# The first norm and the first experts in one block, the router's weights split behind the norm, and the up weights' squares on GpSimd

## The chip, the cores and the metric

One Trainium2 chip, eight cores, one launch. Each core computes the layers over one of the two sequences of 1024 tokens (four cores a sequence) and stores the last layer's output for two of the eight tiles of 128 tokens. The metric is the device time in microseconds of the slowest core.

## What is computed

Activations are tokens by 256 in f32. Six layers follow one another, each with a residual:

```python
x = x + 0.5 * _L0_ffn_ref(_layernorm(x), gate_w, gate_b, w1, w2, w3, sw1, sw2, sw3)
x = x + _L0_attn_ref(_layernorm(x), wq, bq, wk, bk, wv, bv, wo, bo)
x = x + 0.5 * _L0_ffn_ref(_layernorm(x), ...)
x = x + 0.5 * _L1_ffn_ref(_layernorm(x), w_gate_up, w_proj)
x = x + _L1_attn_ref(_layernorm(x), ...)
x = x + 0.5 * _L1_ffn_ref(_layernorm(x), w_gate_up, w_proj)
```

The change lies in the first of them. With xt the normalized tokens:

```python
scores = jnp.sqrt(jax.nn.softplus(xt @ gate_w.T))          # 8 experts
_, idx = jax.lax.top_k(scores + gate_b, 2)
cw = einsum(weights of the two chosen, one_hot(idx))
h = silu(xt @ w1[e].T) * (xt @ w3[e].T) * cw[:, e]         # 176 wide, each expert
y = sum_e h @ w2[e].T + shared expert
```

## The kernel before

All eight experts and the shared one are laid side by side, 1584 hidden columns padded to 13 pieces of 128 (JC). The 1024 tokens go in two halves of 512 (NCH), so the experts take 26 steps. Each f32 activation is kept as two f16 parts, high (XH) and low (XL), and each matmul is done for both.

`first_norm` (L163) is a block of its own. SyncE issues half of x, two norm constants (neghalf, identf), then `loads`: w1 and w3, sel and w2. ScalarE issues the other half of x, gate_w and six gate constants (identb, group, ones, triangle, iota, gate_b, in this order). VectorE takes the statistics of half 0, splits the router's weights into three bf16 parts (`split_gate`, L305: five small operations, each waiting for the one before), takes those of half 1, normalizes both halves and subtracts for the low parts (L229). GpSimd raises the variance to the power of -0.5 (L239), PE transposes (L250), ScalarE makes the high parts (L261). VectorE's last instruction is `dve.wait_ge(k.gate_loaded, 16 * k.n_gate)`: all six gate constants. All engines meet at the block's end.

`experts` (L615) is the next block. SyncE issues `late`: w_gate_up (2 MB) first, then some thirty transfers for later layers. Each other engine has a program with an order written out by hand:

- PE: the router's scores (bank 5), the matmul that sums the gate's squares (L723, behind a wait for VectorE's), then for each step s: `up(s)` with w1 and w3 into two banks, at s = 3 (NORMS) also the norms of the weights' columns (L578, from the squares W2), `down(s - 7)`, `combine(s - 5)` (LEAD is 5, LAG is 2), and work of later layers that hangs beside the steps.
- VectorE: gate squares (L818, L819), softplus (L362 on), the square of w1 (L789), the choice of two experts, with products 0 to 5 between, the bound of the hidden scale (`hs.bound`), `hs.power`, which gives the scale and its inverse, then per step `product`, `low`, `hidden`.
- ScalarE: the square of w3's first half (L752), the router's functions, silu (L766) of each step, w3's second square at step 2; `high` (L748); from step 5 on the scaling of w2's piece by the inverse scale (L775), whose first waits for `hs.ready`; beside it the casts of w_gate_up (L893 to L896) for a later layer.
- GpSimd: the root for the hidden scale (L598), and later layers' work.

Of the kernel before, what the change touches and what calls it, by code (L numbers as in the profile page):

```python
# [8 lines left out]
P = 128  # L9
# [5 lines left out]
D = 256  # L15
KD = D // P
TT = TOK // P

CH = 512
NCH = TOK // CH  # L20
TPC = CH // P
# [4 lines left out]
LEAD = 5  # L26
# [39 lines left out]
LN_EPS = 1e-5  # L66
# [96 lines left out]
def first_norm(k, X, PS, identf, neghalf, XH, XL, loads, route):  # L163

    nc = k.nc
    with ExitStack() as ctx:
        stats = k.stats[:, 0:TT, :]
        w = [k.sb(ctx, f"ln_w{i}", [P, TT], F32) for i in range(7)]
        mean, dif, m2, d2, v1, var, rstd = w
        XN = k.sb(ctx, "ln_xn", [P, 2, TPC, D], F32)  # L170
        stat_done = k.sem("stat_done")
        var_ready = k.sem("var_ready")
        rstd_ready = k.sem("rstd_ready")
        xn_ready = k.sem("xn_ready")
        xt_ready = k.sem("xt_ready")
        hi_ready = k.sem("hi_ready")
        evacuated = k.sem("evacuated")
        with nc.Block() as block:

            @block.sync  # L180
            def _(sp):
                k.load_sync(sp)
                for dst, src, loaded in loads:
                    sp.dma_start(dst, src).then_inc(loaded, 16)

            @block.vector
            def _(dve):
                def tokens(n):
                    dve.wait_ge(k.x_loaded[n], 32)
                    for t in range(TPC * n, TPC * (n + 1)):  # L190
                        token_stats(dve, stats, X, t, stat_done)

                def variance(n):
                    mean, dif, m2, d2, v1, var, _ = (t[:, TPC * n:TPC * (n + 1)] for t in w)
                    st, before = stats[:, TPC * n:TPC * (n + 1), :], (TPC + 6) * n + TPC
                    dve.wait_ge(stat_done, before)
                    dve.tensor_tensor(mean, st[:, :, 1], st[:, :, 4], ALU.add).then_inc(stat_done, 1)
                    dve.tensor_tensor(dif, st[:, :, 1], st[:, :, 4], ALU.subtract).then_inc(stat_done, 1)
                    dve.tensor_tensor(m2, st[:, :, 2], st[:, :, 5], ALU.add).then_inc(stat_done, 1)
                    dve.wait_ge(stat_done, before + 3)  # L200
                    dve.tensor_scalar(mean, mean, 0.5, None, ALU.mult).then_inc(stat_done, 1)
                    dve.tensor_tensor(d2, dif, dif, ALU.mult).then_inc(stat_done, 1)
                    dve.tensor_scalar(v1, m2, 1.0 / D, LN_EPS, ALU.mult, ALU.add).then_inc(stat_done, 1)
                    dve.wait_ge(stat_done, before + 6)
                    dve.scalar_tensor_tensor(out=var, in0=d2, scalar=0.25, in1=v1, op0=ALU.mult, op1=ALU.add).then_inc(var_ready, 1)

                tokens(0)
                variance(0)
                route.split_gate(dve)
                tokens(1)  # L210
                variance(1)

                def normalize(n):
                    dve.wait_ge(rstd_ready, n + 1)
                    if n >= 2:
                        dve.wait_ge(xt_ready, KD * (n - 1))
                    for j in range(TPC):
                        t = TPC * n + j
                        dve.tensor_scalar(XN[:, n % 2, j, :], X[:, t, :], mean[:, t:t + 1], rstd[:, t:t + 1],
                                          ALU.subtract, ALU.mult).then_inc(xn_ready, 1)  # L220

                normalize(0)
                for n in range(NCH):
                    if n + 1 < NCH:
                        normalize(n + 1)
                    chunk = slice(n * CH, (n + 1) * CH)
                    for d in range(KD):
                        dve.wait_ge(hi_ready, KD * n + d + 1)
                        dve.tensor_tensor(XL[:, d, chunk], PS[:, KD * (n % 2) + d, 0:CH], XH[:, d, chunk],  # L229
                                          ALU.subtract).then_inc(evacuated, 1)  # L230
                dve.wait_ge(k.gate_loaded, 16 * k.n_gate)

            @block.gpsimd
            def _(pool):
                pool.wait_ge(k.norm_loaded, 16 * k.n_norm)
                for n in range(NCH):
                    half = slice(TPC * n, TPC * (n + 1))
                    pool.wait_ge(var_ready, n + 1)
                    pool.tensor_tensor(rstd[:, half], var[:, half], neghalf[:, 0:TPC], ALU.pow).then_inc(rstd_ready, 1)  # L239

            @block.tensor
            def _(pe):
                pe.wait_ge(k.norm_loaded, 16 * k.n_norm)
                for n in range(NCH):
                    pe.wait_ge(xn_ready, TPC * (n + 1))
                    if n >= 2:
                        pe.wait_ge(evacuated, KD * (n - 1))
                    for d in range(KD):
                        for j in range(TPC):
                            mm = pe.transpose(PS[:, KD * (n % 2) + d, j * P:(j + 1) * P],  # L250
                                              XN[:, n % 2, j, d * P:(d + 1) * P], identf[:, :])
                        mm.then_inc(xt_ready, 1)

            @block.scalar
            def _(act):
                k.load_scalar(act)
                for n in range(NCH):
                    chunk = slice(n * CH, (n + 1) * CH)
                    for d in range(KD):
                        act.wait_ge(xt_ready, KD * n + d + 1)  # L260
                        act.activation(XH[:, d, chunk], PS[:, KD * (n % 2) + d, 0:CH],  # L261
                                       ACT.Copy).then_inc(hi_ready, 1)

class Route:
# [59 lines left out]
    def scores(self, pe, XH, XL, n=None):  # L325
        sel, _, _ = self.part(n)
        for t in range(sel.start, sel.stop):
            for s, src in enumerate((XH, XL)):
                for d in range(KD):
                    mm = pe.matmul(self.G2[:, t * PARTS * E:(t + 1) * PARTS * E], src[:, d, t * P:(t + 1) * P],  # L330
                                   self.gate[:, d, :, :], start=(s == 0 and d == 0), stop=(s == 1 and d == 1))
        mm.then_inc(self.scores_ready, 1)
# [282 lines left out]
def experts(k, X, PS, XH, XL, W, C, stat_done, beside, route, CWT, squared=None, late=()):  # L615
# [11 lines left out]
    with ExitStack() as ctx:  # L627
# [36 lines left out]
        with nc.Block() as block:  # L664

            if late:
                @block.sync
                def _(sp):
                    for dst, src, loaded in late:
                        sp.dma_start(dst, src).then_inc(loaded, 16)  # L670

            @block.gpsimd
            def _(pool):
                if squared is not None:
                    hs.root(pool, C["neghalf"])
                for s in range(STEPS + LEAD):
                    beside.run("pool", s, pool)

            @block.tensor
            def _(pe):  # L680
# [62 lines left out]
            def _(act):  # L743
# [6 lines left out]
                def square(d):  # L750
                    W2, squares_ready = squared
                    act.activation(W2[:, 1, d, :], W["w3"][:, d, :], ACT.Square).then_inc(squares_ready, 1)  # L752
# [27 lines left out]
            def _(dve):  # L780
# [35 lines left out]

                if squared is not None:
# [2166 lines left out]
def moe_layer(k, X, PS, C, W, XH, XL, norm, beside, loads, late):  # L2984

    with ExitStack() as ctx:
# [4 lines left out]
        first_norm(k, X, PS, C["identf"], C["neghalf"], XH, XL, loads, route)  # L2991
        experts(k, X, PS, XH, XL, W, C, norm.stat_done, beside, route, CWT, (W2, squares_ready), late)
# [255 lines left out]
```

## Time and profile before

| | us |
|---|---|
| median of 3 runs | 575.88 (575.67 to 576.11) |
| the profiled execution | 578.17 |
| its span (slowest core, 6) | 576.4 |
| spans of the other cores | 570.2 to 573.8 |
| busy: PE, VectorE (DVE), ScalarE (ACT), GpSimd (POOL) | 509.2, 428.3, 356.8, 185.7 |

The profile is of one execution, on core 6. Times in it count from the start of the span. PE is TensorE's matmuls, PEld its weight loads, DVE is VectorE, ACT ScalarE, POOL GpSimd, SP SyncE; a name with a q behind it is an engine's sequencer, as where it issues a DMA. The sum for the change is made against the profiled execution and then carried to the median.

### The profile page before, as it was taken

To read this page: it belongs to the slowest core of one execution; us is meant where nothing else is said; L and a number is where in the kernel's file an instruction comes from. 1 tells how busy PE (TensorE), PEld (TensorE's weight loads), DVE (VectorE), ACT (ScalarE), POOL (GpSimd) and SP (SyncE) were. 2 spreads that over 40 slices of the span, in tenths; PEclk is the share of its full clock that TensorE was granted. 3 is DMA by queue.
4 is the path that set the end of the run, shared out by engine and by line. 5 is a ranking of instruction groups with operands and counts; after the bars stand their busy time and mean duration, and the time that the engine had idled before them with its cause. 6 is when DMAs were issued, how large, how long until landed. Compare 5 with 4: busy or idle time off the path is not lost. (4 is left out here: it accounts for less than half of the span.)

```text
span 576.4 us, 10280 instructions; the slowest of 8 cores (570.2 to 576.4 us)
## 1 busy us (share of the span) xinstructions
PE 509.2 (88%) x3814; PEld 250.1 (43%) x3814; DVE 428.3 (74%) x921; ACT 356.8 (62%) x528; POOL 185.7 (32%) x224
## 2 busy tenths in 40 slices
PE   0789999878899899999999998999987997999965
PEld 0435655441312223323323354654564554846544
DVE  4677888666898799999997637879876675664244
ACT  0657774431647587887887885673454866766724
POOL 1010102210037676776564520016602544200004
PEclk9999999995759799999999999999999999999979
DMA  7690000023310000000000000000004300000000
GB/s 215 204 289 5 1 1 1 1 52 90 94 48 1 1 1 2 1 1 2 2 2 3 1 1 1 1 1 1 1 1 103 135 1 0 1 1 2 3 0 18
DMA packets 16288, 18.63 MB, mean 32 GB/s; under 512 B 7992, under 2 KB 13784, under 8 KB 15984
## 3 DMA queue, kind: packets, MB, share of 16 engines
q1 hardware_dynamic: 14688, 17.26, 10.0%
q10 hardware_dynamic: 1552, 0.73, 0.5%
q8 instruction: 30, 0.49, 0.4%
q14 instruction: 18, 0.15, 0.1%
HBM read 16.34 MB, written 1.57 MB: 31 GB/s over the span
## 5 line engine op out<-in xcount | busy, mean ns | idle before, releaser
L1749 DVE TENSOR_REDUCE maxima<-banks 128x1 f32<-128x512 f32 x256 | 159.2, 680 | 17.5 <-PE banks L1585 16.5
L1721 ACT ACTIVATE pt<-banks 128x1024 f32<-128x1024 f32 x128 | 129.0, 1025 | 40.9 <-PE banks L1607 37.0
L1585 PE MATMUL banks<-k_stack,q_stack 48*128 48x512 f16 x256 | 89.8, 428 | 3.9 <-DVE maxima L1749 3.0
L1622 PE MATMUL banks<-pt,v_aug 128*32 128x256 f32 x1024 | 82.1, 402 | 0.0
L1607 PE MATMUL banks<-q_stack,k_stack 58*128 58x512 f16 x256 | 71.6, 403 | 0.0
L1585 PEld LDWEIGHTS banks<-k_stack,q_stack 48*128 48x128 f16 x256 | 21.0, 95 | 72.0 <-DVE maxima L1749 48.8
L1798 POOL TENSOR_TENSOR pt<-pt,own 128x512 f32<-128x512 f32 x32 | 40.7, 1279 | 23.6 <-ACT pt L1721 23.6
L691 PE MATMUL banks<-x_high,w 128*128 128x512 f16 x104 | 40.4, 389 | 1.0 <-DVE moe_s L785 0.8
L2064 PE MATMUL banks<-x_high,w 128*128 128x512 f16 x104 | 39.5, 379 | 1.2 <-DVE w_gate_up L2156 1.2
L691 PE MATMUL banks<-x_low,w 128*128 128x512 f16 x104 | 40.3, 387 | 0.0
L2064 PE MATMUL banks<-x_low,w 128*128 128x512 f16 x104 | 39.4, 379 | 0.0
L1622 PEld LDWEIGHTS banks<-pt,v_aug 128*32 128x32 f32 x1024 | 21.7, 110 | 40.6 <-issue 29.6
L995 PE MATMUL banks<-x_high,wq_ternary 128*128 128x512 f16 (+1 forms) x88 | 30.6, 357 | 2.6 <-DVE ff_h L1107 1.6
L1068 POOL TENSOR_TENSOR ff_ss<-ff_ss,ff_sq 128x512 f32<-128x512 f32 (+1 forms) x21 | 24.6, 1171 | 24.2 <-ACT ff_sq L1040 24.1
L995 PE MATMUL banks<-x_low,wq_ternary 128*128 128x512 f16 (+1 forms) x88 | 30.5, 357 | 0.0
L2124 ACT ACTIVATE w_gate_up<-banks 128x512 f32<-128x512 f32 x26 | 15.5, 595 | 24.0 <-PE banks L2064 23.8
L2084 PE MATMUL banks<-w,q_scale 128*128 128x256 bf16 x208 | 27.1, 273 | 3.7 <-DVE q_scale L2160 2.2
L1107 DVE SCALAR_TENSOR_TENSOR ff_h<-banks,ffn_scale,ff_s 128x512 f32<-128x512 f32 (+1 forms) x22 | 14.4, 653 | 20.1 <-PE banks L995 13.4
L713 PE MATMUL banks<-w,moe_h_halves 128*128 128x256 bf16 x208 | 27.1, 273 | 1.9 <-DVE moe_h_halves L793 1.5
L785 DVE TENSOR_TENSOR moe_s<-banks,moe_s 128x512 f32<-128x512 f32 x26 | 17.9, 687 | 12.0 <-ACT moe_s L766 11.4
L2156 DVE TENSOR_TENSOR w_gate_up<-banks,w_gate_up 128x512 f32<-128x512 f32 x26 | 17.9, 687 | 11.3 <-ACT w_gate_up L2124 7.8
L1018 PE MATMUL banks<-wq_ternary,ff_h_halves 128*128 128x256 bf16 x160 | 21.6, 273 | 4.4 <-DVE ff_h_halves L1077 2.8
(402 smaller groups left out, 1004.0 us busy)
## 6 DMA issues: line engine op xcount, KB each, us to landing
w<-in_w SPq DMA_DIRECT2D x3, 832.0 KB, 13.5
w_gate_up<-in_w_gate_up SPq DMA_DIRECT2D x1, 2048.0 KB, 10.3
v_aug<-in_zeros SPq DMA_DIRECT2D x4, 512.0 KB, 6.3
q_stack<-qk_parts SPq DMA_DIRECT2D x18, 64.0 KB, 2.2
w_proj<-in_w_proj SPq DMA_DIRECT2D x1, 1024.0 KB, 9.6
q_stack<-in_zeros SPq DMA_DIRECT2D x2, 512.0 KB, 7.6
k_stack<-qk_parts SPq DMA_DIRECT2D x12, 48.0 KB, 2.0
x<-in_x ACTq DMA_DIRECT2D x2, 256.0 KB, 6.1
```

Source lines behind the costliest of these rows:

```text
L691: mm = pe.matmul(PS[:, bank, :], w[:, d, cols], src[:, d, n * CH:(n + 1) * CH], start=(d == 0 and q == 0), stop=(d == 1 and q == 1))
L713: mm = pe.matmul(Y[:, j, :], HP[:, b, part, j * P:(j + 1) * P], W["w2"][:, c, :], start=(c == 0 and part == 0 and j % 2 == 0), stop=(c == ...
L995: mm = pe.matmul(PS[:, bank, 0:CH], GU[:, d, cols_at(off + c * P, P)], src[:, d, n * CH:(n + 1) * CH], start=(d == 0 and q == 0), stop=(d ...
L1068: pool.tensor_tensor(SS[:, n % 2, :], SS[:, n % 2, :], SQ[:, b, :], ALU.add).then_inc(ss_ready, 1)
L1585: pe.matmul(PS[:, bank["max", a], :], QS[rows, pair, half * CH + i * P:half * CH + (i + 1) * P], KS[rows, pair // 2, kh * CH:(kh + 1) * CH ...
L1607: pe.matmul(PS[:, 2 * j + e, :], KS[rows, unit, s * P:(s + 1) * P], QS[rows, 2 * unit + j, half * CH:(half + 1) * CH], start=True, stop=Tr ...
L1622: mm = pe.matmul(PO[32 * g:32 * g + 32, cols], VA[:, ev % NKV, key_tile(r), :], PT[:, r % PT_BUF, g, cols], start=(st == 0 and piece == 0) ...
L1721: act.activation(PT[:, r % PT_BUF, 2 * j:2 * j + 2, :], PS[:, 2 * j:2 * j + 2, :], ACT.Exp).then_inc(exp_done, 1)
L1749: dve.tensor_reduce(M[:, p, e * TPC + i:e * TPC + i + 1, kh], PS[:, bank["max", a], :], X_AX, ALU.max).then_inc(max_done, 1)
L1798: pool.tensor_tensor(tile, tile, L["own"][:, :].unsqueeze(1).broadcast_to([P, GRP, P]), ALU.mult).then_inc(own_masked, 1)
L2064: mm = pe.matmul(PS[:, bank, :], w[:, d, cols], src[:, d, n * CH:(n + 1) * CH], start=(d == 0 and q == 0), stop=(d == 1 and q == 1))
L2084: mm = pe.matmul(Y[:, j, :], HP[:, b, part, j * P:(j + 1) * P], W["w2"][:, c, :], start=(c == 0 and part == 0 and j % 2 == 0), stop=(c == ...
```

## The change

The first norm's programs are no longer a block but five functions that the experts' block calls ahead of its own work on each engine, so no engine waits for the others between the two. SyncE thus goes on from `loads` to `late`. The power's exponent is set on GpSimd, not loaded. `split_gate` moves behind the second half's normalization, ahead of the low parts. The scores take each half of the tokens when its low parts are there. The squares of w3 go to GpSimd, behind the norm's powers and the wait for w1 and w3. w2's scaling comes one step later on ScalarE, from step 6 on, behind `high`. The wait for the gate constants stays VectorE's last instruction of the norm's part.

```diff
-def first_norm(k, X, PS, identf, neghalf, XH, XL, loads, route):
+def first_norm(k, ctx, X, PS, identf, XH, XL, loads, route):
...
+    def sync(sp):
+        k.load_sync(sp)
+        for dst, src, loaded in loads:
+            sp.dma_start(dst, src).then_inc(loaded, 16)
...
+        tokens(0)
+        variance(0)
+        tokens(1)
+        variance(1)
...
+        normalize(0)
+        for n in range(NCH):
+            if n + 1 < NCH:
+                normalize(n + 1)
                 route.split_gate(dve)
...
+        dve.wait_ge(k.gate_loaded, 16 * k.n_gate)
+
+    def gpsimd(pool):
+        pool.memset(exponent[:, :], -0.5).then_inc(exponent_set, 1)
+        pool.wait_ge(exponent_set, 1)
+        for n in range(NCH):
+            half = slice(TPC * n, TPC * (n + 1))
+            pool.wait_ge(var_ready, n + 1)
+            pool.tensor_tensor(rstd[:, half], var[:, half], exponent[:, :], ALU.pow).then_inc(rstd_ready, 1)
+        pool.wait_ge(k.norm_loaded, 16 * k.n_norm)
...
+    return Engines(tensor, scalar, vector, gpsimd, sync, evacuated)
...
+            if ready is not None and t % TPC == 0:
+                pe.wait_ge(ready, KD * (t // TPC + 1))
...
+            @block.sync
+            def _(sp):
+                head.sync(sp)
+                for dst, src, loaded in late:
+                    sp.dma_start(dst, src).then_inc(loaded, 16)
 
             @block.gpsimd
             def _(pool):
+                head.gpsimd(pool)
+                W2, squares_ready = squared
+                pool.wait_ge(k.experts_loaded, 32)
+                for d in range(KD):
+                    pool.tensor_tensor(W2[:, 1, d, :], W["w3"][:, d, :], W["w3"][:, d, :], ALU.mult).then_inc(squares_ready, 1)
...
-                if squared is not None:
-                    pe.wait_ge(route.gate_ready, 1)
-                route.scores(pe, XH, XL)
+                head.tensor(pe)
+                pe.wait_ge(route.gate_ready, 1)
+                route.scores(pe, XH, XL, ready=head.added)
...
-                if squared is not None:
-                    act.wait_ge(k.experts_loaded, 32)
-                    square(0)
+                head.scalar(act)
                 for s in range(STEPS + LEAD):
                     if s == 0:
                         route.functions(act)
-                    if s == 2 and squared is not None:
-                        square(1)
...
-                    if LEAD <= s < LEAD + JC and squared is not None:
-                        c = s - LEAD
+                    if LEAD < s <= LEAD + JC and squared is not None:
+                        c = s - LEAD - 1
...
+                head.vector(dve)
```

## Rows read from the trace of the kernel before

**Rows 1.** The page: span and busy times of the engines.

```profile
span 576.4 us, 10280 instructions; the slowest of 8 cores (570.2 to 576.4 us)
...
PE 509.2 (88%) x3814; PEld 250.1 (43%) x3814; DVE 428.3 (74%) x921; ACT 356.8 (62%) x528; POOL 185.7 (32%) x224
```

**Rows 2.** Timeline to 21 us: start, length, engine, line, output<-input, [idle before, releaser].

```profile
4.41 0.53 SPq L184 DMA_DIRECT2D w<-in_w  x1
...
5.30 1.08 ACTq L139 DMA_DIRECT2D gate_b<-in_gate_b  x1
...
18.51 0.69 DVE L229 TENSOR_TENSOR x_low<-banks,x_high 128x512 f16<-128x512 f32 x1 [0.16 <-ACT x_high L261]
...
20.98 0.33 SPq L670 DMA_DIRECT2D w_gate_up<-in_w_gate_up  x1
...
21.02 0.17 DVE L818 TENSOR_TENSOR gate_squares<-gate_w 128x16 f32<-128x16 f32 x1 [1.82 <-PEq L178]
```

**Rows 3.** DMA issues: size, median us to landing; whole stretch, 3.4:3.8 and 4.42:4.9.

```profile
w_gate_up<-in_w_gate_up SPq DMA_DIRECT2D x1, 2048.0 KB, 10.3
...
gate_b<-in_gate_b ACTq DMA_DIRECT2D x1, 32.0 KB, 15.2
...
w<-in_w SPq DMA_DIRECT2D x1, 832.0 KB, 13.5
...
w<-in_w SPq DMA_DIRECT2D x1, 832.0 KB, 15.7
```

**Rows 4.** DMA queues in 10:16, 16:20, 23:30: packets, MB, share of 16 engines.

```profile
DMA packets 644, 1.64 MB, mean 273 GB/s; under 512 B 271, under 2 KB 358, under 8 KB 644
...
q1 hardware_dynamic: 322, 1.57, 82.7%
q10 hardware_dynamic: 322, 0.06, 6.7%
...
q1 hardware_dynamic: 155, 0.77, 46.2%
q10 hardware_dynamic: 339, 0.09, 9.4%
...
DMA packets 127, 2.07 MB, mean 296 GB/s; under 512 B 0, under 2 KB 0, under 8 KB 0
```

**Rows 5.** Groups by line: shapes xcount, busy us, mean ns, idle before and releasers.

```profile
L920 POOL TENSOR_TENSOR w_gate_up<-w_gate_up 128x512 bf16<-128x512 bf16 x8 | 9.3, 1158 | 0.0
...
L752 ACT ACTIVATE weight_squares<-w 128x1664 bf16<-128x1664 bf16 x2 | 3.2, 1591 | 2.5 <-PEq L178 2.5
```

**Rows 6.** Timeline: first up matmuls and the router's chain.

```profile
22.07 0.36 DVE L362 TENSOR_REDUCE rt_sc<-banks 128x64 f32<-128x192 f32 x1 [0.66 <-PE banks L330]
...
22.68 0.63 PE L691 MATMUL banks<-x_low,w 128*128 128x512 f16 x1
```

**Rows 7.** Timeline: VectorE and GpSimd at once, later in the kernel.

```profile
311.44 0.69 DVE L911 SCALAR_TENSOR_TENSOR w_proj<-q_scale,w_proj 128x512 bf16<-128x512 bf16 x1
...
314.68 1.16 POOL L926 TENSOR_TENSOR w_proj<-w_proj,wq_ternary 128x512 bf16<-128x512 bf16 x1
...
315.04 1.34 DVE L911 SCALAR_TENSOR_TENSOR w_proj<-q_scale,w_proj 128x512 bf16<-128x512 bf16 x1
```

**Rows 8.** Timeline of the restart; then busy times (x instructions) of two stretches.

```profile
39.65 0.51 ACT L775 ACTIVATE w<-w,moe_inverse 128x256 bf16<-128x256 bf16 x1 [2.92 <-DVE moe_inverse L612]
...
41.40 0.39 PE L903 MATMUL banks<-w_gate_up,group 128*128 128x512 bf16 x1 [0.61 <-ACT w_gate_up L895]
...
42.38 0.69 DVE L785 TENSOR_TENSOR moe_s<-banks,moe_s 128x512 f32<-128x512 f32 x1 [2.04 <-ACT moe_s L766]
...
43.72 1.05 PE L713 MATMUL banks<-w,moe_h_halves 128*128 128x256 bf16 x8 [0.21 <-DVE moe_h_halves L793]
...
27.00:37.00 10.00, 8.95 (x93) 4.47 (x91) 8.80 (x30) 5.59 (x8) 2.47 (x2) 1.00 0.97 283
47.00:60.00 13.00, 13.00 (x81) 8.11 (x79) 9.18 (x15) 9.83 (x20) 0.00 (x0) 1.00 0.01 2
```

More of the change, by code:

```diff
@@ L160, in token_stats @@
                         X[:, cols_at(t, 1), :].rearrange("p t d -> p (t d)")).then_inc(done, 1)
-def first_norm(k, X, PS, identf, neghalf, XH, XL, loads, route):
[L165 to L208, printed above, removed]
-                route.split_gate(dve)
[L210 to L262, printed above, removed]
@@ new lines, in first_norm, with vector, tokens, variance @@
+def first_norm(k, ctx, X, PS, identf, XH, XL, loads, route):
+    stats = k.stats[:, 0:TT, :]
+    w = [k.sb(ctx, f"ln_w{i}", [P, TT], F32) for i in range(7)]
+    mean, dif, m2, d2, v1, var, rstd = w
+    XN = k.sb(ctx, "ln_xn", [P, 2, TPC, D], F32)
+    exponent = k.sb(ctx, "ln_exponent", [P, TPC], F32)
+    exponent_set = k.sem("exponent_set")
+    stat_done = k.sem("stat_done")
+    var_ready = k.sem("var_ready")
+    rstd_ready = k.sem("rstd_ready")
+    xn_ready = k.sem("xn_ready")
+    xt_ready = k.sem("xt_ready")
+    hi_ready = k.sem("hi_ready")
+    evacuated = k.sem("evacuated")
+    def sync(sp):
+        k.load_sync(sp)
+        for dst, src, loaded in loads:
+            sp.dma_start(dst, src).then_inc(loaded, 16)
+    def vector(dve):
+        def tokens(n):
+            dve.wait_ge(k.x_loaded[n], 32)
+            for t in range(TPC * n, TPC * (n + 1)):
+                token_stats(dve, stats, X, t, stat_done)
+        def variance(n):
+            mean, dif, m2, d2, v1, var, _ = (t[:, TPC * n:TPC * (n + 1)] for t in w)
+            st, before = stats[:, TPC * n:TPC * (n + 1), :], (TPC + 6) * n + TPC
+            dve.wait_ge(stat_done, before)
+            dve.tensor_tensor(mean, st[:, :, 1], st[:, :, 4], ALU.add).then_inc(stat_done, 1)
+            dve.tensor_tensor(dif, st[:, :, 1], st[:, :, 4], ALU.subtract).then_inc(stat_done, 1)
+            dve.tensor_tensor(m2, st[:, :, 2], st[:, :, 5], ALU.add).then_inc(stat_done, 1)
+            dve.wait_ge(stat_done, before + 3)
+            dve.tensor_scalar(mean, mean, 0.5, None, ALU.mult).then_inc(stat_done, 1)
+            dve.tensor_tensor(d2, dif, dif, ALU.mult).then_inc(stat_done, 1)
+            dve.tensor_scalar(v1, m2, 1.0 / D, LN_EPS, ALU.mult, ALU.add).then_inc(stat_done, 1)
+            dve.wait_ge(stat_done, before + 6)
+            dve.scalar_tensor_tensor(out=var, in0=d2, scalar=0.25, in1=v1, op0=ALU.mult, op1=ALU.add).then_inc(var_ready, 1)
+        tokens(0)
+        variance(0)
+        tokens(1)
+        variance(1)
+        def normalize(n):
+            dve.wait_ge(rstd_ready, n + 1)
+            if n >= 2:
+                dve.wait_ge(xt_ready, KD * (n - 1))
+            for j in range(TPC):
+                t = TPC * n + j
+                dve.tensor_scalar(XN[:, n % 2, j, :], X[:, t, :], mean[:, t:t + 1], rstd[:, t:t + 1],
+                                  ALU.subtract, ALU.mult).then_inc(xn_ready, 1)
+        normalize(0)
+        for n in range(NCH):
+            if n + 1 < NCH:
+                normalize(n + 1)
+                route.split_gate(dve)
+            chunk = slice(n * CH, (n + 1) * CH)
+            for d in range(KD):
+                dve.wait_ge(hi_ready, KD * n + d + 1)
+                dve.tensor_tensor(XL[:, d, chunk], PS[:, KD * (n % 2) + d, 0:CH], XH[:, d, chunk],
+                                  ALU.subtract).then_inc(evacuated, 1)
+        dve.wait_ge(k.gate_loaded, 16 * k.n_gate)
[7 more added lines that the diff above has]
+        pool.wait_ge(k.norm_loaded, 16 * k.n_norm)
+    def tensor(pe):
+        pe.wait_ge(k.norm_loaded, 16 * k.n_norm)
+        for n in range(NCH):
+            pe.wait_ge(xn_ready, TPC * (n + 1))
+            if n >= 2:
+                pe.wait_ge(evacuated, KD * (n - 1))
+            for d in range(KD):
+                for j in range(TPC):
+                    mm = pe.transpose(PS[:, KD * (n % 2) + d, j * P:(j + 1) * P],
+                                      XN[:, n % 2, j, d * P:(d + 1) * P], identf[:, :])
+                mm.then_inc(xt_ready, 1)
+    def scalar(act):
+        k.load_scalar(act)
+        for n in range(NCH):
+            chunk = slice(n * CH, (n + 1) * CH)
+            for d in range(KD):
+                act.wait_ge(xt_ready, KD * n + d + 1)
+                act.activation(XH[:, d, chunk], PS[:, KD * (n % 2) + d, 0:CH],
+                               ACT.Copy).then_inc(hi_ready, 1)
+    return Engines(tensor, scalar, vector, gpsimd, sync, evacuated)
@@ L323, in fields, with scores @@
         return {name: t[:, sel, :] for name, t in self.T.items()}
-    def scores(self, pe, XH, XL, n=None):
+    def scores(self, pe, XH, XL, n=None, ready=None):
         sel, _, _ = self.part(n)
         for t in range(sel.start, sel.stop):
+            if ready is not None and t % TPC == 0:
+                pe.wait_ge(ready, KD * (t // TPC + 1))
             for s, src in enumerate((XH, XL)):
@@ L612, in power, with experts @@
         dve.reciprocal(self.inverse[:, :], self.scale[:, :]).then_inc(self.ready, 1)
-def experts(k, X, PS, XH, XL, W, C, stat_done, beside, route, CWT, squared=None, late=()):
+def experts(k, X, PS, XH, XL, W, C, stat_done, beside, route, CWT, head, squared, late):
     nc = k.nc
@@ L664, in experts @@
         with nc.Block() as block:
[L666 to L670, printed above, removed]
+            @block.sync
[3 more added lines that the diff above has]
+                    sp.dma_start(dst, src).then_inc(loaded, 16)
             @block.gpsimd
             def _(pool):
+                head.gpsimd(pool)
+                W2, squares_ready = squared
+                pool.wait_ge(k.experts_loaded, 32)
+                for d in range(KD):
+                    pool.tensor_tensor(W2[:, 1, d, :], W["w3"][:, d, :], W["w3"][:, d, :], ALU.mult).then_inc(squares_ready, 1)
                 if squared is not None:
@@ L748, in high @@
                     act.activation(HP[:, s % 2, 0, :], H[:, s % 2, :], ACT.Copy).then_inc(high_ready, 1)
-                def square(d):
-                    W2, squares_ready = squared
-                    act.activation(W2[:, 1, d, :], W["w3"][:, d, :], ACT.Square).then_inc(squares_ready, 1)
-                if squared is not None:
-                    act.wait_ge(k.experts_loaded, 32)
-                    square(0)
+                head.scalar(act)
                 for s in range(STEPS + LEAD):
@@ L2990, in moe_layer @@
         squares_ready = k.sem("weight_squares_ready")
-        first_norm(k, X, PS, C["identf"], C["neghalf"], XH, XL, loads, route)
-        experts(k, X, PS, XH, XL, W, C, norm.stat_done, beside, route, CWT, (W2, squares_ready), late)
+        head = first_norm(k, ctx, X, PS, C["identf"], XH, XL, loads, route)
+        experts(k, X, PS, XH, XL, W, C, norm.stat_done, beside, route, CWT, head, (W2, squares_ready), late)
 def place_hidden_scale(k, beside, fs, squares, WQ, C, bank, proj, route, squared):
```

## The prediction, written before the changed kernel ran

> **What bounds the kernel now.** I read the page first: the profiled execution has a span of 576.4 us with PE busy for 88% of it, and the chain that ended last is mostly PE [rows 1]. The change touches only the first 50 us or so. So the question is how many microseconds later or earlier that stretch hands over to the steady loop of the experts, which then passes the difference on: from 47 to 60 us PE is busy for 13.00 of 13.00 us [rows 8], and no transfer or engine behind it works to an absolute time.
>
> The second view is the timeline of the first 21 us, over all engines [rows 2]. The last VectorE operation of the first norm, the fourth low part (L229), starts at 18.51 and ends at 19.20. Then nothing computes until SyncE issues the first late load at 20.98 and VectorE starts the gate squares at 21.02. That looks like 1.8 us of block boundary. It isn't. VectorE's program in the first norm ends in a wait for all gate constants, the last of which is gate_b, issued at 5.30 on ScalarE's queue; its landing took 15.2 us [rows 2, 3], so it was there at 20.5. The boundary cost about 0.5 us behind that; the rest is a wait for 32 KB. The block that is removed is therefore not what held the kernel, and the wait for gate_b is still there after the change, on VectorE, ahead of the gate squares.
>
> The third view is the DMA queues, cut into windows [rows 4]. From 10 to 16 us SyncE's queue (q1) and ScalarE's (q10) each moved 322 packets, though q1 moved 1.57 MB and q10 0.06 MB: the small transfers advance one packet for each packet of 6.6 or 3.3 KB of the expert weights. From 16 to 20 us q1 had only 155 left and q10 moved 339: once the expert weights were through, the tail of q10 ran freely, and gate_b landed.
>
> **What the change does, part by part.**
>
> 1. *Late loads.* In the kernel before, SyncE waits at the end of the block until 20.98 [rows 2] before it issues w_gate_up. After the change nothing stands between the last expert load, issued from 4.41 to 4.94 [rows 2], and w_gate_up. So w_gate_up's packets stand directly behind w2's in q1. They are 16 KB each: the queues moved 127 packets and 2.07 MB in the 7 us from 23 to 30, at 296 GB/s [rows 4]. At 16 us q10 still has 339 packets to go and q1 155 up to the end of w2. The surplus of 339 - 155 = 184 packets, all of gate_b among them, now alternates with w_gate_up's (128 of data and 16 that report the landing, 144) and with the first few behind it. gate_b thus lands with w_gate_up, no longer ahead of it. When: the 0.77 + 0.09 MB that 16 to 20 us moved take 2.9 to 3.1 us at the 273 to 296 GB/s of the full windows [rows 4], so until 19.0; w_gate_up's 2.1 MB take 7.1 us more, until 26.1; the landing comes 0.5 us (gate_b: 20.5 against no packet after 20.0) to 1.3 us (w_gate_up: issued 20.98 and 10.3 to landing, 31.3, against 30.0) behind the last packets [rows 3, 4]. That is 26.6 to 27.4; I take 27.0. The lower bound is 25.6, if both move a tenth faster than the windows' rates (16 + 9.1 + 0.5); the upper one is w2's landing, 20.1 (4.41 + 15.7), plus the 8.3 us from 23.0 to w_gate_up's landing, 28.4 [rows 3].
>
> 2. *What waits for it.* VectorE waits at the end of its part of the norm. Behind it are queued the gate squares, the router's softplus and all products. PE's up matmuls are queued behind the gate-norm matmul, which needs those squares, so PE stops too once its scores are through. VectorE started at 21.02; now 27.0: +6.0 us. This cover is gone and nothing hides it: between 27 and 37 us VectorE was busy for 8.80 of 10 us [rows 8], so the chain that is pushed back is a dense one.
>
> 3. *The head itself.* The low parts ended at 19.20. The router's split (L309 to L313, five operations about as short as L818, 0.17 us each [rows 2], one after the other) leaves the place between the two halves and comes back ahead of the low parts: about 1 us gained ahead and at most as much lost behind. The exponent is set by GpSimd and no longer loaded, so GpSimd's power waits for no transfer: a gain or nothing. None of it counts: whatever the norm gains, it was over before gate_b had landed, and still is. The scores too are then long done. Before, softplus's first reduction at 22.07 waited 0.66 us for them [rows 6], 1.05 us behind VectorE's restart; now it comes some 0.4 us behind it, after the two gate squares. Worth -0.6 us.
>
> 4. *Squares of the up weights by GpSimd.* ScalarE sheds two operations of 1591 ns [rows 5]. The first ran beside the scores, ahead of the exponential that waits for VectorE's softplus; the second delayed a silu whose product stood in VectorE's dense chain [rows 8] later still. Worth 0. GpSimd's price is not in the trace for this shape. The nearest row is 1158 ns for 512 bf16 elements [rows 5], so 3.25 times that for 1664, 3.8 us each, 7.5 us for both, bounded below by two times 1.6 us as ScalarE and above by 1.5 us per 512 elements as under contention, 9.8 us. They start when w3 has landed (issued at about 3.4, where its window begins, + 13.5 = 16.9 [rows 3]), so they are over by 24.4, ahead of VectorE's restart at 27.0 and far ahead of the norms matmuls that read them. At 27.0 they cost nothing. Their cover is gate_b's lateness itself; what they cost without it is the first rival.
>
> 5. *The down weights' scaling one step later.* In the kernel before ScalarE stood 2.92 us in front of the first scaling (39.65), waiting for the inverse scale, with the casts of w_gate_up and the silu of step 6 queued behind it; the silu thus came so late that VectorE stood 2.04 us before its product (42.38), and PE 0.61 and 0.21 us in front of L903 and L713 [rows 8]. Now silu 6 and the casts go ahead of the wait. PE sets the pace from 47 us on, so the gain is what PE was kept waiting: at least 0.61 + 0.21 = 0.8 us, at most VectorE's 2.0; I take 1.4 us, the middle, as both ends are as near. The down matmul of step 0 still gets its weights in time, since it needs the high and low parts that ScalarE and VectorE make in the same step.
>
> The clock: the first up matmuls took 0.63 us at 22.68 and such matmuls 0.39 later [rows 6, 8]. PE's pause before them gets longer, so this phase may last one or two matmuls more, 0.2 to 0.4 us; the third up ended 0.5 us before the product that PE waited for, so it costs 0, at most 0.3.
>
> Sum: 6.0 - 0.6 - 1.4 = +4.0 us. The profiled execution took 578.17 us around its span of 576.4, and would take 582.2; the median of the timed runs was 575.88, so I forecast **579.9 us**.
>
> **The rivals.**
>
> *Rival 1: gate_b is on time and GpSimd holds VectorE back.* If q10's tail isn't slowed, VectorE goes on at 20.5 to 21.5. Then it meets GpSimd's second square, until 24.4. The trace shows what such a meeting does: L911, 691 ns by itself (311.44), took 1.34 us at 315.04, while GpSimd's L926 ran from 314.68 to 315.84, as if it had begun only then [rows 7]. Softplus's second operation (L363, both inputs in SBUF) came right behind the reduction of 22.07, at about 22.4; it would come at 24.5: +2.1, less 1.4 from part 5, +0.7 us, 576.6 (575.9 to 577.4). For it: the lock is visible. Against it: the packet counts.
>
> *Rival 2, the other side: faster.* gate_b on time, by packets that hold many descriptors or because SyncE's queue is full and w_gate_up enters late, and the squares out of the way (shorter than 3.8 us, or VectorE slips between them). It decides from a landing before about 22 us. Then 20.5 instead of 21.0, -0.5, and -0.6 and -1.4 from parts 3 and 5: -2.5 us, 573.4. That is also what the change would give if it worked as its parts read. Against it: from 10 to 16 us q10 never got ahead by a packet.
>
> *Rival 3: partly late.* q10 gets more than one packet in per 16 KB packet, and gate_b lands at 22 to 25: +0.7 (floor by the lock) to +2, 576.6 to 577.9.
>
> **How the numbers follow.** Forecast 0.74, rival 1 0.08, rival 2 0.10, rival 3 0.08. The forecast's own range is from 25.6 - 21.0 - 0.6 - 2.0 = +2.0 us (577.9) to 28.4 - 21.0 - 0.6 - 0.8 + 0.3 = +6.3 (582.2). The range takes rival 3 and most of rival 1 in and leaves rival 2 out: 576.0 to 582.5. A measurement can tell about 0.2% here, 1.15 us, so faster is below 574.7 and slower above 577.0: slower 0.82 (forecast, most of rival 3 and a part of rival 1), same 0.07, faster 0.11.
>
> **What would show it.** In the changed kernel's profile w_gate_up is issued by 5.5 us and gate_b's time to landing is about 21 to 22 us, not 15.2; q10 and q1 stay even in packets until then; VectorE's gate squares start at about 27 after some 9 us of idle time released by gate_b's DMA; PE is idle from about 18.7 to 27.5; GpSimd has two operations of about 3.8 us between 17 and 25; silu 6 comes ahead of the first scaling, and VectorE's idle time of 2.04 us is gone. If gate_b lands near 20.5 the forecast is wrong at part 1; if VectorE idles less than 0.5 us after the inverse scale but PE is no earlier, at part 5.

## The result, and the profile after

The changed kernel took 582.02 us (median of four runs, 580.34 to 583.23), the kernel before, timed beside it, 576.0. The ratio is 1.0100, with an interval from 1.0072 to 1.0128. The change costs 4 to 7 us. The profiled executions stand 3.5 us apart: 578.17 us before, 581.71 after. In some executions of each kernel the cores of one die show a lower granted clock and the time is longer; the medians and ratios here and below leave those out.

The page of the changed kernel (slowest core 7; before it was core 6), its span, busy times and granted clock in 40 slices:

```profile
span 579.9 us, 10269 instructions; the slowest of 8 cores (574.4 to 579.9 us)
...
PE 510.2 (88%) x3814; PEld 251.2 (43%) x3814; DVE 428.2 (74%) x921; ACT 354.2 (61%) x526; POOL 191.0 (33%) x227
...
PEclk9689999995758999999999999999999998999978
```

The busy times of PE, VectorE and ScalarE are those of [rows 1] within 1%, and GpSimd has 5.3 us more, for its two squares (5.88 us, below). No engine that was busy before got much more to do; something waits. The timeline of core 7 up to the restart of the router's chain (columns as in [rows 2]):

```profile
4.12 0.43 SPq L182 DMA_DIRECT2D w<-in_w  x1
...
4.59 0.56 SPq L670 DMA_DIRECT2D w_gate_up<-in_w_gate_up  x1
4.86 0.66 ACTq L139 DMA_DIRECT2D gate_b<-in_gate_b  x1
...
14.65 5.88 POOL L678 TENSOR_TENSOR weight_squares<-w 128x1664 bf16<-128x1664 bf16 x2 [3.26 <-DMA w<-in_w]
...
15.81 0.69 DVE L226 TENSOR_TENSOR x_low<-banks,x_high 128x512 f16<-128x512 f32 x1 [0.16 <-ACT x_high L257]
...
25.98 0.17 DVE L816 TENSOR_TENSOR gate_squares<-gate_w 128x16 f32<-128x16 f32 x1 [9.48 <-DMA gate_b<-in_gate_b]
...
26.27 0.35 DVE L362 TENSOR_REDUCE rt_sc<-banks 128x64 f32<-128x192 f32 x1
...
26.86 0.59 PE L696 MATMUL banks<-x_high,w 128*128 128x512 f16 x1
```

w_gate_up goes out 0.04 us behind w2, at 4.59, where it had waited until 20.98 [rows 2]. The norm is over at 16.5 (19.20 on core 6 before), and GpSimd's two squares run from 14.65 to 20.53. All that is of no use: the gate squares start at 25.98, after 9.48 us of idle time that gate_b's landing ends. The transfers with their time to landing, and the queues from 10 to 16 and from 16 to 20 us (packets, MB, share):

```profile
w_gate_up<-in_w_gate_up SPq DMA_DIRECT2D x1, 2048.0 KB, 20.7
...
gate_b<-in_gate_b ACTq DMA_DIRECT2D x1, 32.0 KB, 21.1
```

```profile
DMA packets 735, 1.83 MB, mean 306 GB/s; under 512 B 283, under 2 KB 408, under 8 KB 735
...
q1 hardware_dynamic: 368, 1.75, 94.4%
q10 hardware_dynamic: 367, 0.08, 7.0%
...
q1 hardware_dynamic: 129, 1.37, 98.8%
q10 hardware_dynamic: 130, 0.03, 3.4%
```

gate_b took 21.1 us to land instead of 15.2 [rows 3]. From 10 to 16 us the two queues are even, 368 to 367, as in [rows 4]; from 16 to 20, where ScalarE's queue had run ahead with 339 to 155, they are even again, 129 to 130, now at 1.37 MB to 0.03. They stay even until w_gate_up's data are nearly through. From 22 to 23 us:

```profile
q1 hardware_dynamic: 34, 0.27, 74.9%
q10 hardware_dynamic: 32, 0.01, 3.5%
```

After 23 us ScalarE's queue has 46 packets left, and SyncE's goes on with many small ones (220 packets from 20 to 24 us, against 102). Over the eight cores gate_b took 19.5 to 21.8 us after the change, 12.9 to 15.2 before.

The same chain further on, with VectorE's read of the norms (L586), the restart and the stretches of [rows 8], with 26 to 30 us ahead of them (line numbers are shifted: L782 was L785, L901 L903, L772 L775, L718 L713):

```profile
38.26 0.17 DVE L586 COPY moe_scale_tmp<-banks 128x13 f32<-128x13 f32 x1 [1.13 <-PE banks L578]
...
45.69 0.68 DVE L782 TENSOR_TENSOR moe_s<-banks,moe_s 128x512 f32<-128x512 f32 x1
...
46.06 0.38 PE L901 MATMUL banks<-w_gate_up,group 128*128 128x512 bf16 x1
...
46.34 0.49 ACT L772 ACTIVATE w<-w,moe_inverse 128x256 bf16<-128x256 bf16 x1
...
48.00 1.04 PE L718 MATMUL banks<-w,moe_h_halves 128*128 128x256 bf16 x8
...
26.00:30.00 4.00, 3.59 (x10) 1.61 (x11) 3.32 (x16) 2.59 (x4) 0.00 (x0) 0.50 1.03 308
27.00:37.00 10.00, 10.00 (x44) 4.06 (x43) 8.65 (x28) 6.90 (x10) 0.00 (x0) 0.71 0.83 265
47.00:60.00 13.00, 13.00 (x77) 8.04 (x76) 9.08 (x15) 8.96 (x18) 0.00 (x0) 1.00 0.01 2
```

Three marks of the timeline, as medians over the eight cores of each profile, make the sum readable: the start of the gate squares, the reciprocal that gives the inverse scale, and the first operation of the next norm's variance on VectorE (L461 before, behind the statistics).

| us | gate squares | inverse scale | next norm | first to second | second to third |
|---|---|---|---|---|---|
| before | 20.5 | 38.9 | 121.8 | 18.3 | 82.9 |
| after | 26.0 | 44.1 | 125.3 | 18.2 | 81.2 |

+5.5 us at the first mark, -0.1 to the second, -1.7 to the third: +3.5 us at 121.8. The table's last column is the same on nearly all cores of a kernel, so it tells small edits well apart.

### The profile page after: what moved, and what is told of

It reads as the page before. It is cut to its first block and busy times, and to the rows that moved or that the text cites. A ratio compares the mean times of both kernels' runs of the same rounds, so it can differ in the third digit from the quotient of the medians.

```text
span 579.9 us, 10269 instructions; the slowest of 8 cores (574.4 to 579.9 us)
## 1 busy us (share of the span) xinstructions
PE 510.2 (88%) x3814; PEld 251.2 (43%) x3814; DVE 428.2 (74%) x921; ACT 354.2 (61%) x526; POOL 191.0 (33%) x227
## 5 line engine op out<-in xcount | busy, mean ns | idle before, releaser
L1620 PE MATMUL banks<-pt,v_aug 128*32 128x256 f32 x1024 | 80.8, 396 | 0.1
L1796 POOL TENSOR_TENSOR pt<-pt,own 128x512 f32<-128x512 f32 x32 | 40.7, 1278 | 20.8 <-ACT pt L1719 20.8
L1105 DVE SCALAR_TENSOR_TENSOR ff_h<-banks,ffn_scale,ff_s 128x512 f32<-128x512 f32 (+1 forms) x22 | 14.4, 653 | 22.3 <-PE banks L993 15.3
L718 PE MATMUL banks<-w,moe_h_halves 128*128 128x256 bf16 x208 | 27.1, 273 | 1.4 <-DVE moe_h_halves L790 1.3
L763 ACT ACTIVATE moe_s<-banks 128x512 f32<-128x512 f32 x26 | 15.3, 592 | 18.3 <-PE banks L696 18.3
L2154 DVE TENSOR_TENSOR w_gate_up<-banks,w_gate_up 128x512 f32<-128x512 f32 x26 | 17.9, 687 | 11.3 <-ACT w_gate_up L2122 7.8
L1016 PE MATMUL banks<-wq_ternary,ff_h_halves 128*128 128x256 bf16 x160 | 21.8, 275 | 4.6 <-DVE ff_h_halves L1075 2.8
```

What stands on the lines that cost most here:

```text
L718: mm = pe.matmul(Y[:, j, :], HP[:, b, part, j * P:(j + 1) * P], W["w2"][:, c, :], start=(c == 0 and part == 0 and j % 2 == 0), stop=(c == ...
L1016: mm = pe.matmul(Y[:, j, :], HP[:, b, part, j * P:(j + 1) * P], PR[:, c, :], start=(c == 0 and part == 0 and j % 2 == 0), stop=(c == FC - ...
L1620: mm = pe.matmul(PO[32 * g:32 * g + 32, cols], VA[:, ev % NKV, key_tile(r), :], PT[:, r % PT_BUF, g, cols], start=(st == 0 and piece == 0) ...
L1796: pool.tensor_tensor(tile, tile, L["own"][:, :].unsqueeze(1).broadcast_to([P, GRP, P]), ALU.mult).then_inc(own_masked, 1)
```

## The experiments

The theory: gate_b is late because SyncE's queue and ScalarE's alternate packet by packet and w_gate_up's packets hold 16 KB; VectorE's wait for it is what the kernel pays. The rivals: more bytes in flight, whatever their packets; GpSimd's squares, if GpSimd and VectorE exclude each other for a whole instruction (the lock, below); some other part of the change. All ratios below are to the kernel before, timed in the same rounds.

**SyncE waits for the gate constants.** On the changed kernel:

```diff
                 head.sync(sp)
+                sp.wait_ge(k.gate_loaded, 16 * k.n_gate)
                 for dst, src, loaded in late:
```

> The changed kernel, but SyncE waits for the six gate constants before it issues the late loads. Theory 1 (gate_b was late because w_gate_up's 16 KB packets alternate with ScalarE's queue): gate_b lands after 15 us again, VectorE restarts near 20, not 26, and the time is 573 to 574.5 us, below the kernel before (-0.4 us for the block boundary, -0.3 for the scores, -1.5 for the restart after the inverse scale). Rival (GpSimd's squares hold VectorE back as soon as it isn't waiting for gate_b): GpSimd's squares take 5.9 us from 14.7 and are over by 20.6, so at most 0.5 us of it is seen; were they stretched beyond 22, the time would be 576 or more. Rival (something else of the change costs 6 us): no move, 580 to 582.

Measured: ratio 0.9999 (0.9982 to 1.0016), median 575.97 us. gate_b took 12.7 to 14.4 us on the eight cores, the gate squares started at 19.6 (median), and the 6 us are gone. So the late loads are what delays gate_b. But the expected gain on top did not come, and the marks show where most of it went: from the gate squares to the inverse scale it is 19.6 us now, not 18.2. Core 2, VectorE and GpSimd:

```profile
14.05 5.87 POOL L679 TENSOR_TENSOR weight_squares<-w 128x1664 bf16<-128x1664 bf16 x2 [2.74 <-DMA w<-in_w]
...
18.33 1.63 DVE L817 TENSOR_TENSOR gate_squares<-gate_w 128x16 f32<-128x16 f32 x1 [1.91 <-DMA gate_b<-in_gate_b]
...
20.46 0.23 DVE L363 SCALAR_TENSOR_TENSOR rt_nab<-rt_sc 128x64 f32<-128x64 f32 x1
```

The gate squares, 0.17 us of work, take 1.63 and end at 19.96, right behind GpSimd's squares at 19.92. I had expected at most 0.5 us of this; it is a rival's mechanism that is real.

**w_gate_up in eight pieces.** On the changed kernel, the wait for them raised to match:

```diff
-                for dst, src, loaded in late:
+                raw, raw_dram, raw_loaded = late[0]
+                for i in range(Ternary.GATE_UP):
+                    sp.dma_start(raw[:, i, :], raw_dram[:, i, :]).then_inc(raw_loaded, 16)
+                for dst, src, loaded in late[1:]:
```

> The changed kernel with the 2 MB of w_gate_up as eight transfers of 2 KB a partition, not one of 16 KB a partition; same bytes, same place in SyncE's queue, same moment. Theory 1 (the queues alternate packet by packet): ScalarE's last 184 packets now stand against 184 packets of 2 KB, 0.4 MB, 1.3 us: gate_b lands some 16 to 17 us after its issue, VectorE restarts at 20.5 to 21.5 and the time is 573.5 to 575.5. Rival (gate_b is late because 2 MB more are in flight, whatever their packets): gate_b lands after 21 us as in the changed kernel, and the time stays at 580 to 582.

Measured: ratio 1.0003 (0.9984 to 1.0021), median 576.0. The landing on core 0 and its queues from 16 to 20 and from 20 to 24 us:

```profile
w_gate_up<-in_w_gate_up SPq DMA_DIRECT2D x8, 256.0 KB, 14.4
...
gate_b<-in_gate_b ACTq DMA_DIRECT2D x1, 32.0 KB, 16.1
...
q1 hardware_dynamic: 293, 0.91, 93.2%
q10 hardware_dynamic: 229, 0.05, 6.1%
...
q1 hardware_dynamic: 764, 1.39, 97.8%
q10 hardware_dynamic: 52, 0.01, 1.3%
```

Same bytes at the same moment, and ScalarE's queue is through 5 us earlier: 16.1 us to gate_b's landing (14.1 to 17.9 over the cores), gate squares at 21.5. In the first stretch ScalarE's queue moved 229 packets for 0.91 MB of SyncE's; the changed kernel moved 130 for 1.37 MB. Not the bytes but the size of the packets between is what gate_b waits for. The alternation itself is even only until 18 us here (131 to 130 packets from 16 to 18); from 18 to 20 SyncE's queue moved 162 small packets to 99, and why is not shown. The time missed the expected range by half a microsecond. The next norm comes at 120.9, 0.9 us before the kernel before (120.8 with SyncE's wait), yet both kernels take as long as the kernel before; where that microsecond goes stays open.

**Only w_gate_up early.** The kernel before, with one transfer moved across the block's end:

```diff
-        first_norm(k, X, PS, C["identf"], C["neghalf"], XH, XL, loads, route)
+        first_norm(k, X, PS, C["identf"], C["neghalf"], XH, XL, loads + late[:1], route)
-        experts(k, X, PS, XH, XL, W, C, norm.stat_done, beside, route, CWT, (W2, squares_ready), late)
+        experts(k, X, PS, XH, XL, W, C, norm.stat_done, beside, route, CWT, (W2, squares_ready), late[1:])
```

> The kernel before with one edit: w_gate_up is issued right behind w2, inside the first norm's block. Theory 1: gate_b's time to landing grows from 15 to about 21 us, the block ends at 26 to 27 instead of 21, and the whole goes to 581 to 582 us (+5.5 to +6; no restart gain here). Rival (the late landing needs the rest of the change, such as the missing boundary or ScalarE's shorter program): 576.

Measured: ratio 1.0117 (1.0091 to 1.0143), median 582.57. Core 4: gate_b's landing, the queues from 16 to 20 us, the gate squares:

```profile
gate_b<-in_gate_b ACTq DMA_DIRECT2D x1, 32.0 KB, 20.7
...
q1 hardware_dynamic: 158, 1.35, 95.8%
q10 hardware_dynamic: 158, 0.04, 4.3%
...
26.43 0.18 DVE L818 TENSOR_TENSOR gate_squares<-gate_w 128x16 f32<-128x16 f32 x1 [7.19 <-PEq L178]
```

That is +6.7 us, half a microsecond above the expected range. One moved transfer by itself costs more than the whole change, and 158 to 158 packets show how. From the gate squares on this kernel runs like the kernel before: 18.3 and 82.9 us between the marks.

**Only the later scaling.** The kernel before:

```diff
-                    if LEAD <= s < LEAD + JC and squared is not None:
-                        c = s - LEAD
+                    if LEAD < s <= LEAD + JC and squared is not None:
+                        c = s - LEAD - 1
```

> The kernel before with only the scaling of w2 one step later on ScalarE. My step 5: VectorE's idle 2.04 us before the product of step 6 goes and PE is 1.4 us ahead from 47 us on: 574.4 us (574.0 to 575.2). Rival (PE or the casts take the gain back): 576.

Measured: ratio 0.9967 (0.9954 to 0.9981), median 574.27: by the ratio -1.9 us (-1.1 to -2.6), and faster than both kernels. Core 2, the rows that answer to [rows 8]:

```profile
40.09 0.68 DVE L785 TENSOR_TENSOR moe_s<-banks,moe_s 128x512 f32<-128x512 f32 x1
...
40.46 0.38 PE L903 MATMUL banks<-w_gate_up,group 128*128 128x512 bf16 x1
...
42.40 1.04 PE L713 MATMUL banks<-w,moe_h_halves 128*128 128x256 bf16 x8
```

The product has no idle time ahead of it any more (2.04 us before), nor have the two PE operations (0.61 and 0.21). From the inverse scale to the next norm it is 81.4 us, 1.5 less than before.

**Only GpSimd's squares.** The kernel before; GpSimd squares w3 at the start of the experts' block and ScalarE's two squares go:

```diff
             def _(pool):
+                W2, squares_ready = squared
+                pool.wait_ge(k.experts_loaded, 32)
+                for d in range(KD):
+                    pool.tensor_tensor(W2[:, 1, d, :], W["w3"][:, d, :], W["w3"][:, d, :], ALU.mult).then_inc(squares_ready, 1)
```

> The kernel before with one edit: GpSimd squares the up weights, at the start of the experts' block. Nothing covers them here: they run from about 20.5 to 26.4 us, beside VectorE's router chain. Theory (GpSimd and a VectorE operation with two SBUF inputs exclude each other for a whole instruction): two VectorE operations among the first dozen stretch to the end of a square, together by 3 to 4 us, the inverse scale comes at 42 instead of 38.7, and the time is 579 to 580. Rival (what held the gate squares for 1.6 us in the run where SyncE waited was something else): 575.5 to 576.5.

Measured: ratio 1.0085 (1.0061 to 1.011), median 581.01: +4.9 us, a little more than expected. Core 2 (the slowest), VectorE beside GpSimd:

```profile
20.15 5.88 POOL L677 TENSOR_TENSOR weight_squares<-w 128x1664 bf16<-128x1664 bf16 x2 [7.31 <-POOLq L178]
...
20.16 2.97 DVE L817 TENSOR_TENSOR gate_squares<-gate_w 128x16 f32<-128x16 f32 x1 [2.21 <-PEq L178]
...
23.64 2.46 DVE L363 SCALAR_TENSOR_TENSOR rt_nab<-rt_sc 128x64 f32<-128x64 f32 x1
```

Two operations of 0.17 and 0.23 us take 2.97 and 2.46, each to the end of a GpSimd square (23.1 and 26.0). First to second mark: 22.6 us, 4.3 more than before. This part of the change, at no cost under gate_b's lateness, is a loss without that cover.

**The wait where its data are read.** The changed kernel, VectorE's wait for the gate constants moved from the norm's end to the first reader:

```diff
-        dve.wait_ge(k.gate_loaded, 16 * k.n_gate)
...
                 square(0)
+                dve.wait_ge(k.gate_loaded, 16 * k.n_gate)
                 route.choose(dve, "bi", "oh1")
```

> The changed kernel with VectorE's wait for the gate constants moved from the end of the norm to right before the choice of the experts, which is the first to read one. gate_b still lands near 26 us. Theory (the loss is that wait, and its place in VectorE's queue): the 4.9 us of softplus and squares that stood behind it, and PE's first ups, now run before 26; choice at 26 instead of 31, time 576.5 to 578. Rival (the late packets of w_gate_up cost in another way too): above 579.

Measured: ratio 1.0011 (0.9995 to 1.0027), median 576.48, the lower end of the expected range. Core 7:

```profile
15.91 0.17 DVE L815 TENSOR_TENSOR gate_squares<-gate_w 128x16 f32<-128x16 f32 x1
...
17.04 2.74 DVE L362 SCALAR_TENSOR_TENSOR rt_nab<-rt_sc 128x64 f32<-128x64 f32 x1
...
19.82 2.85 DVE L364 TENSOR_SCALAR rt_sp<-rt_sc 128x64 f32<-128x64 f32 x1
...
27.42 0.23 DVE L392 TENSOR_TENSOR rt_bi<-rt_wt,gate_b 128x64 f32<-128x64 f32 x1 [0.93 <-DMA gate_b<-in_gate_b]
```

The choice (L392 here) starts at 27.42, after 0.93 us of waiting for gate_b, where it was at 30.86 in the changed kernel. gate_b is as late as ever; only the place of the wait in VectorE's program has changed, and some 5 us come back (ratio 1.0011 for 1.0100). The softplus operation of 2.74 us is again GpSimd's lock. The one behind it, 0.20 us of work with one SBUF input, took 2.85 and ended at 22.67, where GpSimd's second square ended at 22.62.

**Together.** The changed kernel with the wait before the choice, the squares back on ScalarE, and once SyncE's wait, once the pieces. Beside the diffs shown above:

```diff
                 head.scalar(act)
+                act.wait_ge(k.experts_loaded, 32)
+                square(0)
                 for s in range(STEPS + LEAD):
                     if s == 0:
                         route.functions(act)
+                    if s == 2:
+                        square(1)
```

> The changed kernel with three edits: SyncE waits for the gate constants before the late loads, VectorE's wait for them goes right before the choice, and the squares of the up weights go back to ScalarE. Theory: gate_b lands near 19.5 and isn't waited for; softplus starts near 17.5, 4 to 4.5 us ahead of the kernel before; with the 1.9 us of the later scaling the time is 569.5 to 571. Risk: the late loads start no earlier than before, so the fold of the rotations may now wait 1 to 2 us for them: then 571 to 572.

> As the one with the wait on SyncE, but the late loads go at once, with w_gate_up as eight transfers of 2 KB a partition. gate_b lands near 21.6 us, about when the choice wants it (21.5 to 22). Theory: 569.5 to 571, and no wait for late loads. Rival (the further packets still slow ScalarE's queue by more than a microsecond): 571.5 to 573.

Measured: 0.9917 (0.9898 to 0.9937), median 571.08, and 0.9912 (0.9888 to 0.9935), median 571.01. Both are 0.8 to 0.9% faster than the kernel before. Core 6 of the one with pieces:

```profile
17.95 0.17 DVE L822 TENSOR_TENSOR gate_squares<-gate_w 128x16 f32<-128x16 f32 x1
...
19.12 0.22 DVE L362 SCALAR_TENSOR_TENSOR rt_nab<-rt_sc 128x64 f32<-128x64 f32 x1
...
23.32 0.23 DVE L392 TENSOR_TENSOR rt_bi<-rt_wt,gate_b 128x64 f32<-128x64 f32 x1
```

The gate squares come at 17.95, 8 us before those of the changed kernel, and nothing is waited for at the choice (core 0 waited 1.40 us there for gate_b, no other core did). The median core's inverse scale comes at 35.1 and 35.9 us, 3 to 4 us before the kernel before. The feared wait for late loads does not show: the last column of the marks is 81.2 us in both.

**The same with GpSimd's squares.** The version with pieces and the wait at the choice, without the diff just shown.

> As the best version with w_gate_up in pieces, but GpSimd keeps the squares of the up weights, as the changed kernel has them. VectorE now comes to its gate squares near 17, with GpSimd's squares in flight from 14.7 to 20.5. Theory (lock): the gate squares and softplus's second operation end with a GpSimd square each, the latter near 20.5 and not 18, +2.5 us: 573 to 575. Rival (VectorE slips between, the squares are free): 571 to 572, as with ScalarE.

Measured: 0.9994 (0.9948 to 1.0041), median 575.82. The interval is wide, but it lies above that of the version with ScalarE's squares (0.9888 to 0.9935), and the marks say by how much: first to second 22.0 us instead of 18.1. The lock costs 3.9 us there, more than the 2.5 that I expected: I had put the end of GpSimd's second square, and of the softplus operation that it holds, at 20.5 us; the squares ended at 20.8 to 22.6 on the eight cores, as w3 landed at different times.

## Why the prediction was right, and where it was off

The direction and the mechanism held, and the time lies in the range. It is 2.1 us above the forecast of 579.9, though, and half a microsecond below the range's end. The sizes, against the marks:

*Part 1 and 2, gate_b's landing and VectorE's wait*: forecast 27.0 and +6.0 us, measured 26.0 and +5.5. The packet count did it: 184 packets of surplus less w_gate_up's 144 leaves 40, and ScalarE's queue had 46 to go at 23 us, when w_gate_up was nearly through. The pieces and the single early transfer show it from both sides. By "DMA: Bandwidth & Descriptors" of the Trainium skill, section "Queues, rings and completion order", a queue is drained for some 9 to 17 descriptors before the switch, and by an estimate from that figure the surplus of 184, some 12 an engine, would have passed in a turn or two; 129 to 130 and 158 to 158 records, of some 10 KB on one side and a quarter of a KB on the other, speak against it here, and the measurement decides.

*Part 3, the scores*: forecast -0.6, measured -0.1, because the term for the clock, put at 0 to 0.3 us, was mis-sized. The 0.6 us in front of softplus's first reduction did go (26.27, 0.29 us behind the gate squares). But PE stood still for 9 us, where core 6 before had stood for 3.2, and was granted 0.50, the lower of its two levels (1.2 GHz), from 26 to 30 us and 0.71 on average from 27 to 37. Thirteen up matmuls took 0.63 us, one every 0.43, where six had on core 6 before; the norms matmuls came later for it, and VectorE stood 1.13 us in front of L586, where it had not waited on core 6 before. The cores tell the two terms apart: on 4, 5 and 6, which had 7 to 9 such matmuls and no wait at L586, the first mark to the second takes 17.5 to 17.7 us, the whole 0.6 less than before; on the other five, with 10 to 14, it takes 18.0 to 18.8, longer by the wait of 0.41 to 1.13 us. At the median the clock took back 0.5 us. With w_gate_up early PE paused for some 8 us too (8.56 on core 4), but there the scores still ran behind the pause, ahead of the ups, and no core waited at L586.

*Part 4, GpSimd's squares*: free, as forecast, since they were over at 20.5, ahead of gate_b's landing. Each took 2.96 us, not 3.8, and they started at 14.65, not 16.9. That they are free only under gate_b's lateness was the first rival, and the run with them alone shows it at +4.9 us. By "SBUF — State Buffer" of the Trainium skill, section "Who interferes with whom", GpSimd and a VectorE operation with two SBUF inputs exclude each other for a whole instruction; the 2.97 and 2.46 us agree.

*Part 5, the scaling*: forecast -1.4, between 0.8 and 2.0; measured -1.7 by the marks, and alone -1.5 by the marks and -1.9 by the ratio.

The sum of the forecast, +4.0, stands against +3.5 at the next norm and +3.5 between the profiled executions. That it comes so near is in part luck: the landing was 0.5 us less than forecast, the scores with the clock 0.5 us more, the scaling 0.3 us less. Against the timed runs, +6.0 (+4 to +7), the sum is 2 us short. One reason is the step from the profiled execution to the median: the kernel before was profiled in an execution 2.3 us above its median, the changed kernel in one 0.3 us below its own, so that 582.2 was forecast and 581.71 measured for the one, 579.9 and 582.02 for the other. And the range's upper end is worked out for a gate_b that lands at 28.4; it landed at 26.0, so the time got near that end in another way.

What goes beyond 3.5 us in the timed runs isn't settled. The median core's span went from 572.35 to 576.4 us in the profile and was 577.35 to 577.5 in the other three runs. Part of it may be the clock later on: over the 48 core records of six kernels, the time from the next norm to the end is 436.3 us plus 0.60 times the time lost to the granted clock (one less the clock, summed), with a correlation of 0.99. After the change core 7 lost 29.5 us and the other seven 20.0 to 26.8; but the slowest core before, 6, had lost 28.0, and from the next norm to the end the two took 454.0 and 454.2 us. In three of the four runs core 7 was the slowest at a mean of 0.937 to 0.940; in the fourth it had 0.957 and was the slowest at 578.4, and that run was the shortest, 580.34. The other kernels with a later restart also lie beyond their marks in the timed runs, by 1.1 us each (+5.6 and +6.7 with w_gate_up early, +3.8 and +4.9 with GpSimd's squares); no run shows why.

The rivals: gate_b on time was not the case; what it would have given with the squares in the way, 576.6, is near what the run with SyncE's wait gave (575.97), and the faster case needs the squares back on ScalarE.

## What to carry to other kernels

When a boundary between blocks goes, look at what it held back, not only at what it made wait: here it kept 2 MB off the queues until the last small constant had landed. Put a wait for a constant right before its first reader, and give small transfers that are wanted soon either a head start or small packets as neighbours. An operation moved to GpSimd is free only while VectorE has nothing to do that the lock can hold: operations with two SBUF inputs (2.97, 2.74 and 2.46 us for some 0.2), and in some cases one with a single input (2.85 and, below, 2.82).

## What the hardware showed that I had not expected

GpSimd's square of 1664 bf16 elements took 2958 ns where 512 elements of a product of two tensors take 1158 [rows 5]: not 3.25 but 2.55 times. A fixed part of some 0.36 us and 1.56 ns an element would give both, an estimate from these two numbers alone.

A VectorE cast with a single SBUF input was held as well. Core 0 of the kernel with pieces, while GpSimd squared:

```profile
15.51 2.82 DVE L311 CAST gate_parts<-rt_gate_rest 128x16 bf16<-128x16 f32 x1
```

0.17 us of work took 2.82 and ended at 18.33, where GpSimd's first square, begun at 15.30, ended at about 18.3. By the same section of "SBUF — State Buffer", a cast may take both ports and then falls under the lock; the row agrees.

The stretch from the inverse scale to the next norm took 82.9 us on every core with the early scaling and 81.2 to 81.4 with the late one, whatever happened before it: PE's loop passes a delay on unchanged.
